# A four-layer graph attention kernel: softmax per slot with scanned row maxima, in place of a matrix of scores

**Profiler page.** How to read it: one execution, slowest core, us unless ns; L and a number is a source line. 1 busy time by engine, 2 the same in 40 slices (tenths; PEclk the granted TensorE clock), 3 DMA queues, 4 the chain that set the end, 5 groups by cost and what they waited for, 6 DMA issues and landing times.

```text
span 700.7 us, 11225 instructions
## 1 busy us (share of the span) xinstructions
PE 409.7 (58%) x3625; PEld 365.4 (52%) x3625; DVE 388.3 (55%) x1697; ACT 401.0 (57%) x861; POOL 382.7 (55%) x396
## 2 busy tenths in 40 slices
PE   2426613222212799972486788537768970688673
PEld 1325512212112799862476687436667860587663
DVE  1899858985225448971225578202465841226677
ACT  3583988878781569850255567106555830546563
POOL 0211427887787710006777772377777507777770
PEclk9999999999999999975699889559997975788897
DMA  8993899999951200001222221022222211222221
GB/s 305 419 379 127 343 401 412 399 369 400 381 217 16 27 9 9 17 32 26 28 27 28 36 39 41 23 29 27 28 28 44 38 35 23 27 28 36 39 39 38
DMA packets 21108, 87.07 MB, mean 124 GB/s; under 512 B 6835, under 2 KB 10998, under 8 KB 16694
## 3 DMA queue, kind: packets, MB, share of 16 engines
q1 hardware_dynamic: 10022, 73.70, 26.5%
q0 software_dynamic: 10880, 11.51, 12.2%
q10 hardware_dynamic: 144, 1.08, 0.4%
HBM read 80.90 MB, written 5.37 MB: 123 GB/s over the span
## 4 chain that ended last, share of the span: by engine, by line
POOL 34%; issue 15%; PE 15%; ACT 12%; DMA 11%; DVE 10%; POOLq 0%; ACTq 0%; DVEq 0%
POOL xg L395 32%; DMA arena<-in_adj_t 9%; ACT arena L666 5%; PE bank L551 3%; PE bank L452 3%; PE bank L577 3%; PE bank L564 2%; ACT xt L643 2%; ACT arena L719 2%; DMA xg<-table,index 2%; ACT begun L679 2%; ACT ended L680 1%; PE bank L443 1%; DVE key L1031 1%; PE bank L548 1%
## 5 line engine op out<-in xcount | busy, mean ns | idle before, releaser
L395 POOL DMA_INDIRECT xg<-table,index x340 | 330.7, 973 | 212.5 <-DMA table<-wh 110.8
L710 ACT ACTIVATE arena<-bank,sloped_own 128x256 f32<-128x256 f32 (+3 forms) x144 | 76.5, 535 | 191.3 <-PE bank L551 190.7
L1004 DVE CUSTOM_DVE_ANT_0 arena<-bank,arena 128x256 f32<-128x256 f32 (+3 forms) x144 | 71.5, 500 | 185.9 <-ACT arena L710 185.0
L666 ACT ACTIVATE arena<-arena,half 128x4096 bf16<-128x4096 int32 x32 | 118.4, 3706 | 32.0 <-DMA arena<-in_adj_t 30.1
L551 PE MATMUL bank<-packed,xg 128*128 128x128 f32 x744 | 122.8, 305 | 0.0
L551 PEld LDWEIGHTS bank<-packed,xg 128*128 128x128 f32 x744 | 115.9, 221 | 2.5
L548 PE MATMUL bank<-penalty,ident_b 128*128 128x256 bf16 (+3 forms) x144 | 49.5, 344 | 110.5 <-DMA xg<-table,index 107.4
L577 PE MATMUL bank<-xg,arena 128*128 128x64 f32 x744 | 105.5, 280 | 0.0
L577 PEld LDWEIGHTS bank<-xg,arena 128*128 128x128 f32 x744 | 100.3, 204 | 2.2
L719 ACT ACTIVATE arena<-arena,neg_max 128x256 f32<-128x256 f32 (+3 forms) x144 | 80.5, 560 | 2.6 <-DVE neg_max L1013 2.6
L548 PEld LDWEIGHTS bank<-penalty,ident_b 128*128 128x128 bf16 x144 | 17.6, 122 | 120.7 <-DMA xg<-table,index 117.7
(11 more groups left out here) (101 smaller groups left out, 596.4 us busy)
## 6 DMA issues: line engine op xcount, KB each, us to landing
arena<-in_adj_t SPq DMA_DIRECT2D x32, 2048.0 KB, 12.5
xg<-table,index POOLq DMA_INDIRECT x340, 2.7
table<-wh SPq DMA_DIRECT2D x24, 132.0 KB, 1.7
table<-wh ACTq DMA_DIRECT2D x1, 1056.0 KB, 15.5
x<-in_x SPq DMA_DIRECT2D x1, 1024.0 KB, 11.0
out_x<-x SPq DMA_DIRECT2D x8, 128.0 KB
slot_row<-in_c_slot_row SPq DMA_DIRECT2D x1, 768.0 KB, 11.5
packed<-in_c_packed SPq DMA_DIRECT2D x1, 343.0 KB
```

The lines of the kernel that those rows point to most:

```text
L395: pool.indirect_dma_start(out=xg[:, c, :], out_offset=None, in_=table[l][:, :], in_offset=bass.IndirectOffsetOnAxis(ap=index[:, c:c + 1], ...
L666: nc.scalar.activation(masks[:, k % 2, :], arena[:, k % 3, :], ACT.Sign, bias=half[:, :]).then_inc(mask_made, 1)
L710: nc.scalar.activation(score[:, n % RING, 0:m * P], score_ps[n % len(score_ps)][:, 0:m * P], ACT.Relu, bias=sloped_own[:, k:k + 1], scale= ...
L1004: nc.vector.tensor_tensor_reduce(out=y, in0=score_ps[n % len(score_ps)][:, 0:m * P], in1=y, scale=1.0, scalar=MASKED, op0=ALU.add, op1=ALU ...
```

**Timings so far.**

| | before |
|---|---|
| time, median of 3 (lowest to highest) | 698.29 us (697.19 to 698.36) |
| profiled execution: its time / its span | 702.68 us / 700.7 us |
| PE busy / VectorE / ScalarE / GpSimd | 409.7 / 388.3 / 401.0 / 382.7 us |
| building phase, to the overflow flag | 0 to about 231 us |
| layer 0 after the flag | about 231 to 318 us |
| layer 1 / 2 / 3, from its first gather | 318.3 to 447.5 / to 576 / to 700.7 us |

**Computes.**

```python
Wh = x @ W
e = (Wh @ a_src)[:, None] + (Wh @ a_dst)[None, :]
e = jnp.where(e > 0, e, ALPHA * e)
attention = jax.nn.softmax(jnp.where(adj > 0, e, NEG_BIG), axis=1)
x = _layernorm(x + jax.nn.elu(attention @ Wh), axis=-1)   # layer 1: a bias and no elu
```

**Patch.** The matrix of scores goes. Each slot gets its own edge score: the row's own score is spread to slots by a matmul with the 0/1 matrix of rows x slots (the number split in three bf16 parts), and the slope is applied to the column of a chunk. The columns of a group are transposed so that chunks lie on partitions, and two scans (forwards and backwards, reset at the start of each row's run) give every slot the maximum of its row; these are transposed back. Exponentials are then one number per slot, stored in the score's column; VectorE multiplies the gathered features by them, and TensorE sums features and weights (65 columns) with the turned 0/1 matrix, which is made once in layer 0. The penalty matrix of the building phase is left out, with two waits of GpSimd there. Work goes by groups of four tiles instead of tiles, in rounds of one group.

```diff
# VectorE, building phase
-                v.wait_ge(slots_made, k0 + n)
-                nc.vector.tensor_scalar(penalty[...], inrow[...], 2.0, -MASKED / 2,
-                                        ALU.subtract, ALU.mult).then_inc(penalty_made, 1)
# TensorE
+                def spread_own(l):
+                    pe.wait_ge(own_split, l + 1)
...
+                            t = nc.tensor.matmul(own_ps[:, 3 * c:3 * c + 3], inrow[:, at:at + P], pieces3[:, k, 1::2],
+                                                 start=(k == tiles[0]), stop=(k == tiles[-1]))
+                    t.then_inc(own_spread, 1)
+                def window(src, a, b, w):
+                    n = b - a
+                    nc.tensor.matmul(window_ps[0:n, 0:w], src[:, a:b], ident[:, P - w:P], start=True, stop=True)
+                    nc.tensor.matmul(window_ps[0:n - 1, w + P:2 * w + P], src[:, a + 2:b + 1], ident[:, 0:w],
+                                     start=True, stop=True)
+                    return nc.tensor.matmul(window_ps[0:n, w:w + P], src[:, a + 1:b + 1], ident[:, :],
+                                            start=True, stop=True)
+                def aggregate(l, g):
...
+                    pe.wait_ge(weighted, ng + 1)
...
+                            t = nc.tensor.matmul(agg_ps[ng % 2][:, j * (F + 1):(j + 1) * (F + 1)], slots_in[:, at:at + P],
+                                                 xg[:, FIRST[k] + c, 0:F + 1],
+                                                 start=(c == 0), stop=(c == CHUNKS[k] - 1))
                 for l in range(LAYERS):
+                    spread_own(l)
...
+                    if l == 0:
+                        pe.wait_ge(marked, 1)
+                        for g in range(GROUPS):
+                            turn_marks(g)
+                        pe.wait_ge(mark_copied, GROUPS)
+                        turn_slots(0)
+                    for i in range(GROUPS + 1):
+                        if i < GROUPS:
+                            turn_edges(l, i)
+                            if l == 0 and i + 1 < GROUPS:
+                                turn_slots(i + 1)
+                            turn_most(l, i)
+                        if i >= 1 and l < LAYERS - 1:
+                            pe.wait_ge(x_made, l * GROUPS + i)
+                            turn_rows((l + 1) * GROUPS + i - 1, i - 1, xt_copied)
+                        if i < GROUPS:
+                            aggregate(l, i)
+                        if i >= 1 and l < LAYERS - 1:
...
+                            project_rows((l + 1) * GROUPS + i - 1, l + 1)
# VectorE
+                def edges(l, g):
+                    a, b = GROUP_CHUNKS[g]
+                    v.wait_ge(gathered[g], 16 * (b - a) * (l + 1))
+                    e = edge[:, 1 + a:1 + b]
+                    link(nc.vector.scalar_tensor_tensor(out=e, in0=own_slot[:, a:b], scalar=0.5, in1=xg[:, a:b, TCOL],
+                                                        op0=ALU.mult, op1=ALU.add))
+                    nc.vector.scalar_tensor_tensor(out=e, in0=e, scalar=ALPHA[l], in1=e, op0=ALU.mult,
+                                                   op1=ALU.max).then_inc(edge_made, 1)
+                def most(l, g):
+                    a, b = GROUP_CHUNKS[g]
+                    n, w, at = b - a, REACH[g], RESET_AT[g]
+                    end = 2 * w + P
+                    v.wait_ge(window_made, l * GROUPS + g + 1)
+                    link(nc.vector.tensor_tensor_scan(ahead[0:n, 0:end], resets[0:n, at:at + end], window_ps[0:n, 0:end],
+                                                      MASKED, ALU.add, ALU.max))
+                    nc.vector.tensor_tensor_scan(behind[0:n, 0:w + P][:, ::-1], resets[0:n, at + w + 1:at + end + 1][:, ::-1],
+                                                 ahead[0:n, w:end][:, ::-1], MASKED, ALU.add,
+                                                 ALU.max).then_inc(most_made, 1)
+                def weigh(l, g):
+                    a, b = GROUP_CHUNKS[g]
+                    v.wait_ge(exped, l * GROUPS + g + 1)
+                    nc.vector.tensor_tensor(xg[:, a:b, 0:F], xg[:, a:b, 0:F],
+                                            xg[:, a:b, TCOL:TCOL + 1].broadcast_to([P, b - a, F]),
+                                            ALU.mult).then_inc(weighted, 1)
...
+                    for i in range(GROUPS + 1):
+                        if i < GROUPS:
+                            edges(l, i)
+                        if i >= 1:
+                            combine(l, i - 1)
+                        if i < GROUPS:
+                            most(l, i)
+                        if i >= 1:
+                            norm_stats(l, i - 1)
+                        if i < GROUPS:
+                            shift(l, i)
+                        if i >= 1:
+                            norm_rows(l, i - 1)
+                        if i < GROUPS:
+                            weigh(l, i)
# ScalarE
+                    for i in range(GROUPS + 1):
+                        if l == 0 and i + 1 < GROUPS:
+                            copy_slots(i + 1)
+                        if i >= 1:
+                            if ELU[l]:
+                                elu_part(l, i - 1)
+                            estimate_rstd((i - 1) % 2, GROUP, -2.0, var_made, ln_made, rstd_made, l * GROUPS + i)
+                        if i < GROUPS:
+                            exponentials(l, i)
+                        if i >= 1 and l < LAYERS - 1:
+                            copy_xt((l + 1) * GROUPS + i - 1)
+                            copy_wh((l + 1) * GROUPS + i - 1, i - 1)
```

More of the change, by code:

```diff
@@ L79 @@
 GROUPS = TILES // GROUP
[L80 to L114, removed]
+GROUP_CHUNKS = [(FIRST[g * GROUP], FIRST[(g + 1) * GROUP]) for g in range(GROUPS)]
+GROUP_PAIRS = [(PLACE[g * GROUP], PLACE[(g + 1) * GROUP]) for g in range(GROUPS)]
+assert all(OFFSET[g * GROUP] == 0 for g in range(GROUPS))
+GROUP_OF_CHUNK = [[g for g in range(GROUPS) if GROUP_CHUNKS[g][0] <= c < GROUP_CHUNKS[g][1]][0] for c in range(NCH)]
+MAXN = max(b - a for a, b in GROUP_CHUNKS)
+REACH = [32 * -(-max(ROOM[g * GROUP:(g + 1) * GROUP]) // 32) for g in range(GROUPS)]
+RESET_AT = [sum(2 * r + P + 1 for r in REACH[:g]) for g in range(GROUPS + 1)]
+TURN = 8
+TURNS = [(p, min(TURN, GROUP_PAIRS[g][1] - p)) for g in range(GROUPS) for p in range(GROUP_PAIRS[g][0], GROUP_PAIRS[g][1], TURN)]
+TURNS_OF = [[t for t, (p, n) in enumerate(TURNS) if GROUP_PAIRS[g][0] <= p < GROUP_PAIRS[g][1]] for g in range(GROUPS)]
 CONST_WIDTHS = [P, P, P, WORDS_C + 1, NCH, MAXR, BITS, TILES, 2 * TILES]
@@ L201, in gat_kernel @@
         xg = sb("xg", [P, NCH, WX], F32)
[L203 to L208, removed]
+        slots_in = arena[:, 0:3, :].bitcast(F32).rearrange("p a n -> p (a n)")[:, 0:PLACE[TILES] * P]
+        own3 = sb("own3", [P, TILES, 3], F32)
+        own_slot = sb("own_slot", [P, NCH], F32)
+        start_mark = sb("start_mark", [P, 1 + NCH], F32)
+        resets = sb("resets", [MAXN, RESET_AT[GROUPS]], F32)
+        edge = sb("edge", [P, 1 + NCH], F32)
+        shifted = sb("shifted", [P, MAXN], F32)
+        ahead = sb("ahead", [MAXN, 2 * max(REACH) + P], F32)
+        behind = sb("behind", [MAXN, max(REACH) + P], F32)
+        dense_t = sb("dense_t", [P, GROUP * P], F32)
+        seg_sum = sb("seg_sum", [P, 1], F32)
         sloped_own = sb("sloped_own", [P, TILES], F32)
@@ L271, in gat_kernel @@
         written = sem("written")
-        gathered = [sem(f"gathered{k}") for k in range(TILES)]
+        gathered = [sem(f"gathered{g}") for g in range(GROUPS)]
         sum_made = sem("sum_made")
         sum_copied = sem("sum_copied")
[L275 to L279, removed]
+        marked = sem("marked")
+        mark_turned = sem("mark_turned")
+        mark_copied = sem("mark_copied")
+        slots_turned = sem("slots_turned")
+        slots_copied = sem("slots_copied")
+        own_split = sem("own_split")
+        own_spread = sem("own_spread")
+        own_read = sem("own_read")
+        edge_made = sem("edge_made")
+        window_made = sem("window_made")
+        most_made = sem("most_made")
+        most_turned = sem("most_turned")
+        shift_made = sem("shift_made")
         exped = sem("exped")
-        turned = sem("turned")
-        turned_copied = sem("turned_copied")
+        weighted = sem("weighted")
         aggregated = sem("aggregated")
@@ L375, in slot_rows @@
                     pool.wait_ge(signed, k + 1)
-                    nc.gpsimd.tensor_tensor(inrow[:, at:at + w], begun[:, at:at + w], ended[:, at:at + w],
-                                            ALU.subtract).then_inc(slots_made, 1)
+                    nc.gpsimd.tensor_tensor(inrow[:, PLACE[k] * P:PLACE[k] * P + w], begun[:, at:at + w],
+                                            ended[:, at:at + w], ALU.subtract).then_inc(slots_made, 1)
             def columns(b):
@@ L391, in columns, with gather @@
```

(127 more changed lines are left out.)

135 lines of the change are left out of this document (47 added, 88 removed).

**Predicted.** Layers 1 to 3 were taken as bound by GpSimd's gathers plus a serial tail, layer 0 as becoming latency-bound. 698.3 + 16 (layer 0) + 9 (tails) - 1 (building phase) = 722 us, range 703 to 740.

**After the run.** Slower: a run takes 14.4% more time than it did.

The changed kernel takes 799.75 us (median of 10, 797.1 to 802.41) against 698.37 us of the kernel before, measured beside it: a ratio of 1.144, with an interval of 1.1413 to 1.1467. It is 101 us slower. The profiled execution spans 796.7 us against 700.7 us.

The account below looks back on a forecast made before the run.

Parts of the forecast that it names:

- The direction and the place: Whole kernel: slower, chance 0.79; layer 0 adds 16 us, the tails of layers 1 to 3 add 9 us.
- the gathers themselves: Layers 1 to 3, GpSimd: the 85 row gathers per layer stay, at 1.25 us each, about 106 us.
- the length of a round: One group's round: 7 us on VectorE (combine, normalisation about 3, scans and weights about 2), 8 us with the aggregation.
- the price: Aggregation on TensorE: 0.14 us per instruction, from 25.8 us over 186; 16 instructions in a round.
- The rest of the round: VectorE's combine in a round: 0.86 us of products, 0.43 of residual, two small operations.
- Layer 0: Becomes latency-bound: 18 us start, first round 6, seven rounds of 8 to 10, end 13; about 103 us instead of 87.
- The ends of layers 1 to 3: After the last gather: landing 2.5, round 7, aggregation and last combine 8, turn to store 6; 24 us, 3 more each.
- The building phase: Before layer 0: VectorE's penalties, taken away, give back 1 us.

**Why the prediction was wrong.**

**The main cause.** The change removes most of ScalarE's work and much of TensorE's, but it puts the steps of a group in one round in which TensorE and VectorE wait for each other, and TensorE works through that round at the half clock. Either part can be taken away by itself. With the aggregation issued beside the next group's scans, at a granted clock of 0.50 to 0.59, the kernel took 736.75 us instead of 799.75; with matmuls added whose output nobody reads, which held the granted clock at 0.78 to 0.92 in the layers, it took 747.1 us in the order of the change. Neither alone brings back the kernel before (699 us beside them); with the new order everywhere and unread matmuls in layer 0 alone (granted 0.89 there) it took 721.89 us. On the chain of work that ended last the aggregation holds 20% of the changed kernel's span, against 3% before, and GpSimd 13% against 34%; with the new order alone these are 9% and 35%. The order shows in VectorE's wait for the aggregation over the whole changed kernel:

```profile
L1057 DVE TENSOR_TENSOR den<-bank,lonely 128x4 f32<-128x4 f32 x32 | 5.2, 162 | 114.9 <-PE bank L589 114.9
```

With the new order alone these combines waited 0.0 us for it. Not all of the 114.9 us lengthens the kernel, since part of it passes while GpSimd still gathers.

**The direction and the place were right.** Slower, by a layer 0 that becomes a chain of latencies and by longer ends of layers 1 to 3, with the gathers themselves nearly unchanged: all of this the traces show. The size was off by a factor of four: 24 us forecast, 101 measured.

**The step that failed is the length of a round.** The forecast put a round at 8 us (8 to 10 in layer 0): 7 us of VectorE's work, and 1 us more for an aggregation of 16 instructions at 0.14 us. Those 16 instructions alone are 2.2 us at that price, so its terms add up to 9.2 us in series; the 8 counted on an overlap of the two, without a reason, and the order of the change has none. Measured in layer 1, a round is 10.8 us: 7.25 us from VectorE's first operation to the start of the aggregation, and then 3.5 us of aggregation, for which VectorE waits. The second fault is the price. The 0.14 us came from layer 1 of the kernel before, at a granted clock of 0.81 to 0.83; after the change, at 0.50, an instruction takes 0.22 us. With unread matmuls and a granted clock of 1.00, a round took 8.42 us, 6.4 to the start of the aggregation and 2.0 for it. That this is close to the 8 us of the forecast is partly luck: VectorE's part was put 0.6 us too high and the aggregation 1 us too low.

**The clock was taken over from the kernel before.** The forecast did not ask what clock TensorE would have with much of its work removed. Its busy time alone would not have told: before, it was busy for 57.1 of 92.0 us in the gathers of layer 1, at a granted 0.81; after, for 82.2 of the 120.05 us of layer 0, at 0.52. Why the clock fell with this change was not separated.

**The rest of the round was counted as VectorE's.** Projection and the turn of the edges stand between the aggregation and the next scan on TensorE: at the half clock 2.7 us, against the 2.2 us of the combine that runs beside them, so that VectorE waits 0.45 us more in each round. The forecast had only VectorE's combine there.

**Layer 0** was forecast to take 103 us after the flag instead of 87: 18 us until the first slots are ready, a first round of 6, seven rounds of 8 to 10, and an end of 13. From its first operation in layer 0 at 222.3 us the changed kernel took 18.9, 17.9, 90.8 (13.0 a round) and 12.2 us. Start and end were right; the rounds were not. The first group has 54 instructions of aggregation in series: at 0.14 us each they would take 7.6 us, more than the 6 us of the whole round, and they took 11.75. Six of the seven rounds after it, 12.7 to 14.5 us long, also hold the turning of the slots on TensorE and their copies on ScalarE; the seventh, without them, took 11.3 us. With order and clock both mended in layer 0, the stretch in which GpSimd idles, 118.9 us in the changed kernel, was 71.2 and 76.9 us in the two runs that did so, against 69.3 before.

**The ends of layers 1 to 3**, from the last gather on, were forecast at 24 us instead of 21. They are 36.5, 40.0 and 29.2 us, against 21.3, 20.2 and 16.1 before. The forecast had one round between the last gather and the end; but rounds of 10.8 us are longer than the 7.5 to 10 us in which the gathers of a late group are issued, and the delay adds up: in layer 1 the scans of the last group begin 17 us after the last gather. With unread matmuls and a granted 0.92 the end of layer 2 took 22.9 us; with the new order alone, at the half clock, the ends of layers 1 and 2 took 25.7 and 27.4. So the end that was forecast is nearly reached by mending either part.

**The building phase** was forecast 1 us shorter. The gathers of layer 0 at its end were over 5.8 us earlier. The change removes the penalties and two of GpSimd's waits there; no run undid that part by itself, so how much of the 5.8 us is its doing stays open.

**What stays open** is the last 22 us of the run with the new order everywhere and the high clock in layer 0: its layers 1 to 3 are still 6 to 9 us longer than before, at the half clock and with one round more at the end of a layer than in the changed kernel; its layer 0 idles GpSimd 7.6 us longer. This was not separated. What the clock costs in the whole kernel is also known only from rounds and single layers, since the filler came to lie on the critical path elsewhere.

**What to carry to other kernels.**

A TensorE duration holds for the granted clock at which it was read, and a change that takes TensorE's work away can change that clock: price what is left at both levels, 0.12 us (1.97 us for 16) and 0.22 us for one aggregation instruction here. And when work shrinks, look at what stands in series in one round: less work per engine bought nothing here while the engines took turns, and letting one group's aggregation run beside the next group's scans was worth 63 us, with the aggregation's instructions as slow as before.

**What the runs showed of the hardware.**

In the changed kernel the clock fell where TensorE first waited for VectorE's weights in layer 0. From 240 to 244 us TensorE was busy for 3.38 of 4.00 us, at a granted clock of 1.00; in the next 4 us, with a wait of 2.58 us, for 1.12, at 0.72; and from 248 to 256 us for all of the 8.00 us, at 0.50. The first 54 instructions of aggregation, which begin behind that wait, took 11.75 us. The granted clock stayed at 0.50 to the end, although TensorE was busy for 82 of the 120 us of layer 0.

More surprising is the order with the aggregation beside the next group's scans: in 34.00 us of layer 2 TensorE was busy for 33.08 us with fp32 matmuls and weight loads, back to back by the profile, and the granted clock was 0.50 throughout. In layer 0 of the same order the granted clock was 0.59; with bf16 matmuls of 256 columns added there it was 0.89 and 0.95 in two runs. The Trainium skill, in "TensorE: Matmul & The Clock Gate", section "What's actually happening", says that the throttled state is the default and that a busy TensorE releases it. The fall to 0.50 behind waits agrees with that; the 33.08 busy us of 34.00 at 0.50 differ from it, as far as the profile's busy time tells, and there the measurement decides.

Filler isn't free: 10 unread matmuls took 1.26 us at the full clock but 2.31 us at the half, and where TensorE had no gap a round of 7.75 us became one of 10.0 us with them.
